# Second attention: Q of two chunks in one go on the quarters of the TensorE array

### What is the reference?

```python
def _L1_conv_ref(x, Wk, bk, Wq, bq, Wv, bv, Wr, br, head_count):
    ...
    k = jax.nn.relu(_conv1x1(x, Wk, bk).reshape(B, head_count, hk, N))
    q = jax.nn.relu(_conv1x1(x, Wq, bq).reshape(B, head_count, hk, N))
    v = _conv1x1(x, Wv, bv).reshape(B, head_count, hv, N)
    context = jnp.einsum('bhkn,bhvn->bhkv', k, v)
    attended = jnp.einsum('bhkv,bhkn->bhvn', context, q)
    agg = attended.reshape(B, Cv, H, W)
    return _conv1x1(agg, Wr, br)
...
x = x + _L1_conv_ref(_ln_c(x), L1_conv_Wk, L1_conv_bk, L1_conv_Wq, L1_conv_bq, ...)
```

### Which lines change?

Q is no longer formed for each chunk by one 128 x 128 x 512 matmul. At each odd chunk four matmuls of 64 rows x 64 columns x 512 form the Q of that chunk and of the even one before it, each on another quarter of the array: the rows are those of the upper or lower image, the columns say which of the two chunks. So one bank holds the upper image's Q of both chunks and a second bank that of the lower image. ScalarE takes one bank in the same step and the other one in the next, into buffers of their own (`qa`, `qb`), and DMAs of 64 partitions x 512 bring each half to its place in A: four of 128 KB for a pair of chunks. The normalised input `xs` has four buffers in place of two. Both halves of the K times input product share one bank (the second bank for Q was one of theirs), so that product now waits for the copy of the chunk before. At the end the DMA queue waits until all of Q has landed.

```diff
@@ -468,20 +468,24 @@
 
 
 
+
     def __init__(self, nc, m, out, e):
         self.nc, self.m, self.out, self.e = nc, m, out, e
-        self.s = m.sems("a1", *TURN_SEMS, "one", "xin0", "xin1", "xsp", "xs", "k", "q", "eq", "kb", "ekt", "kx", "kxs")
+        self.s = m.sems("a1", *TURN_SEMS, "one", "xin0", "xin1", "xsp", "xs", "k", "q", "eqa", "eqb", "qd0", "qd1", "kb", "ekt", "kx",
+                        "kxs")
         cut = Carver(m.Y)
         self.wide, self.D = P + 2, C + 1
         self.xst = [cut(CH) for _ in range(2)]
         self.side = turn_side(m, cut, self.wide)
         self.ek = [cut(CH) for _ in range(2)]
         self.ekT = [cut(CH) for _ in range(2)]
-        self.xs = [cut(CH) for _ in range(2)]
+        self.xs = [cut(CH) for _ in range(SIDES)]
         out.kx = cut(NCH * self.D)
         out.cut = cut
-        self.xsP, self.kP, self.qP = m.PS[5], m.PS[3], m.PS[6]
-        self.kxP = [m.PS[2][:, 0:self.D], m.PS[4][:, 0:self.D]]
+        late = Carver(m.Y[:, (PAIRS - 1) * HW:])
+        self.qa, self.qb = [[late(CH) for _ in range(2)] for _ in range(2)]
+        self.xsP, self.kP, self.qP = m.PS[5], m.PS[3], [m.PS[6], m.PS[2]]
+        self.kxP = [m.PS[4][:, par * P:par * P + self.D] for par in range(2)]
         self.norm = turn_norm(nc, m, self.s, self.side, m.w("eps6"))
 
     def begin(self, part, eng, s):
@@ -499,13 +503,21 @@
             sp.wait_ge(s.tok, i - 1)
         sp.dma_start(self.xst[two], m.X[:, cols(i)]).then_inc((s.xin0, s.xin1)[two], 16)
 
+    def q_home(self, sp, j):
+
+        s, A = self.s, self.m.A
+        for q, buf, there in ((slice(0, C), self.qa[j % 2], s.eqa), (slice(C, P), self.qb[j % 2], s.eqb)):
+            sp.wait_ge(there, j + 1)
+            for odd in range(2):
+                sp.dma_start(A[q, cols(2 * j + odd)], buf[odd * C:(odd + 1) * C, :]).then_inc((s.qd0, s.qd1)[j % 2], 16)
+
     def tensor(self, pe, k, u):
         nc, m, s, e, side, wide, D = self.nc, self.m, self.s, self.e, self.side, self.wide, self.D
         i, two, four, _ = chunk(k, u, 0)
         if live(i):
             pe.wait_ge(s.ekt, i + 1)
-            if after(i, 2):
-                pe.wait_ge(s.kxs, i - 1)
+            if after(i, 1):
+                pe.wait_ge(s.kxs, i)
             for t in range(T):
                 for h in range(2):
                     c = t * wide + h * (wide - D)
@@ -523,7 +535,7 @@
             for t in range(T):
                 mm = nc.tensor.transpose(self.xsP[:, t * P:(t + 1) * P], tiles(side.xT[four])[:, t, :], m.w("I"))
             mm.then_inc(s.xsp, 1)
-        i, two, _, _ = chunk(k, u, 2)
+        i, two, four, half = chunk(k, u, 2)
         if live(i):
             if isinstance(i, int) and i == 0:
                 pe.wait_ge(e.gt, NCH)
@@ -531,13 +543,22 @@
             pe.wait_ge(s.xs, i + 1)
             if after(i, 1):
                 pe.wait_ge(s.kb, i)
+            if two == 1 and after(i, 2):
+                pe.wait_ge(s.eqa, half)
+                pe.wait_ge(s.eqb, half)
             for t in range(T):
-                mm = nc.tensor.matmul(self.kP[:, t * P:(t + 1) * P], self.xs[two][:, t * P:(t + 1) * P], m.w("WK1"),
+                mm = nc.tensor.matmul(self.kP[:, t * P:(t + 1) * P], self.xs[four][:, t * P:(t + 1) * P], m.w("WK1"),
                                       start=True, stop=True)
             mm.then_inc(s.k, 1)
-            if after(i, 1):
-                pe.wait_ge(s.eq, i)
-            nc.tensor.matmul(self.qP[:, :], m.w("WQ1"), self.xs[two], start=True, stop=True).then_inc(s.q, 1)
+            if two == 1:
+                if isinstance(i, int) and i == 1:
+                    pe.wait_ge(e.xgd, (E - 2) * NCH)
+                for odd in range(2):
+                    for h in range(2):
+                        q, to = slice(h * C, (h + 1) * C), slice(odd * C, (odd + 1) * C)
+                        mm = nc.tensor.matmul(self.qP[h][to, :], m.w("WQ1")[q, h * C:(h + 1) * C],
+                                              self.xs[four - 1 + odd][q, :], start=True, stop=True)
+                mm.then_inc(s.q, 1)
         i, two, _, half = chunk(k, u, 6)
         if live(i):
             if isinstance(i, int) and i == 0:
@@ -556,16 +577,19 @@
             if after(i, 2):
                 act.wait_ge(s.kx, i - 1)
             nc.scalar.activation(self.ekT[two], self.ek[two], ACT.Relu).then_inc(s.ekt, 1)
-        i, two, _, _ = chunk(k, u, 3)
+        i, two, four, half = chunk(k, u, 3)
         if live(i):
             act.wait_ge(s.xsp, i + 1)
-            if after(i, 2):
-                act.wait_ge(s.q, i - 1)
-            nc.scalar.activation(self.xs[two], self.xsP[:, :], ACT.Copy).then_inc(s.xs, 1)
-        i, two, _, _ = chunk(k, u, 2)
-        if live(i):
-            act.wait_ge(s.q, i + 1)
-            nc.scalar.activation(m.A[:, cols(i)], self.qP[:, :], ACT.Relu, bias=m.w("bq1")).then_inc(s.eq, 1)
+            if after(i, SIDES):
+                act.wait_ge(s.q, half - 1)
+            nc.scalar.activation(self.xs[four], self.xsP[:, :], ACT.Copy).then_inc(s.xs, 1)
+        for at, bank, buf, done in ((2, self.qP[0], self.qa, s.eqa), (1, self.qP[1], self.qb, s.eqb)):
+            i, two, four, half = chunk(k, u, at)
+            if live(i) and two == 1:
+                act.wait_ge(s.q, half + 1)
+                if after(i, SIDES):
+                    act.wait_ge((s.qd0, s.qd1)[four // 2], 64 * (k + (u + at) // SIDES))
+                nc.scalar.activation(buf[four // 2], bank[:, :], ACT.Relu, bias=m.w("bq1")).then_inc(done, 1)
 
     def gpsimd(self, pool, k, u):
         i, two, four, _ = chunk(k, u, 4)
@@ -929,8 +953,13 @@
                 if s in (NCH - 8, NCH - 7):
                     second.load(sp, *divmod(s - NCH + 8, SIDES))
             steps(sp, 8, step, behind=behind)
-            for i in range(2, NCH):
-                second.load(sp, *divmod(i, SIDES))
+            for i in range(2, NCH + 6):
+                if i < NCH:
+                    second.load(sp, *divmod(i, SIDES))
+                if i >= 7 and i % 2 == 1:
+                    second.q_home(sp, (i - 7) // 2)
+            for landed in (second.s.qd0, second.s.qd1):
+                sp.wait_ge(landed, 64 * NCH // 4)
 
         @block.gpsimd
         def _(pool):

```

### What did one profiled run look like?

One profiled execution on the slowest core, in us unless ns is written; L12 is line 12 of the kernel. 1 busy time (PEld: TensorE's weight loads), 2 busy tenths in 40 slices (PEclk: granted clock), 3 DMA queues, 4 the chain that ended last, 5 costly groups with the idle time before them and its releaser, 6 DMA issues. The chain is left out here.

```text
span 791.6 us, 17233 instructions
## 1 busy us (share of the span) xinstructions
PE 686.8 (87%) x4148; PEld 397.8 (50%) x4176; DVE 646.4 (82%) x1898; ACT 472.5 (60%) x1040; POOL 449.4 (57%) x903
## 2 busy tenths in 40 slices
PE   5999999488599989999999889999986999968970
PEld 3666665224443443444433335777753455536860
DVE  4999997599778788788788777777755999978997
ACT  2666665027778778778776224666651565647980
POOL 3555553525477777677777575665530666650570
PEclk9999999599699999999999999999996999998995
DMA  5222220003444453454343321212201444420019
GB/s 178 81 67 66 69 65 1 28 1 106 133 126 137 112 134 106 133 132 131 110 130 95 97 62 53 75 73 80 80 2 63 178 185 166 179 80 1 1 55 371
DMA packets 40672, 78.00 MB, mean 99 GB/s; under 512 B 5424, under 2 KB 5552, under 8 KB 40496
## 3 DMA queue, kind: packets, MB, share of 16 engines
q1 hardware_dynamic: 40624, 77.46, 30.5%
HBM read 18.71 MB, written 16.78 MB: 45 GB/s over the span
## 5 line engine op out<-in xcount | busy, mean ns | idle before, releaser
L316 POOL TENSOR_TENSOR YA<-YA 128x512 f32<-128x512 f32 x96 | 100.1, 1042 | 110.3 <-DVE YA L303 82.9
L1168 DVE TENSOR_TENSOR YA<-PS,YA 128x512 f32<-128x512 f32 x192 | 125.3, 683 | 22.3 <-PE PS L1068 17.7
L270 DVE BATCH_NORM_STATS2 YA<-PS 128x6 f32<-128x64 f32 x768 | 109.7, 217 | 27.5 <-PE PS L262 27.5
L1088 PE MATMUL PS<-YA 128*64 128x512 f32 x512 | 123.8, 605 | 0.0
L1006 ACT ACTIVATE YA<-YA,small 64x256 f32 (+1 forms) x128 | 107.4, 839 | 4.7 <-DVE small L810 1.4
L943 POOL TENSOR_TENSOR YA<-YA 128x512 f32<-128x512 f32 x64 | 81.4, 1275 | 33.2 <-ACT YA L996 33.2
L262 PEld LDWEIGHTS PS<-W,YA 128*128 128x128 f32 x384 | 46.9, 144 | 49.6 <-issue 40.4
L262 PE MATMUL PS<-W,YA 128*128 128x128 f32 x384 | 60.0, 281 | 12.3 <-DMA YA<-x_dram 9.0
L1068 PE MATMUL PS<-YA 128*128 128x512 bf16 x171 | 62.6, 388 | 8.8 <-DVE YA L1168 3.3
L307 ACT ACTIVATE YA<-YA,W 128x8 f32<-128x8 f32 x96 | 28.5, 297 | 67.4 <-POOL YA L290 67.4
L303 DVE TENSOR_TENSOR YA<-PS,YA 128x512 f32<-128x512 f32 x96 | 65.3, 680 | 3.9 <-POOL YA L284 2.1
(11 more groups left out here) (199 smaller groups left out, 1607.9 us busy)
## 6 DMA issues: line engine op xcount, KB each, us to landing
YA<-x_dram SPq DMA_DIRECT2D x64, 256.0 KB, 2.8
X<-YA SPq DMA_DIRECT2D x64, 256.0 KB, 2.3
YA<-YA SPq DMA_DIRECT2D x128, 128.0 KB, 2.3
YA<-X SPq DMA_DIRECT2D x32, 256.0 KB, 2.3
x_scratch<-YA SPq DMA_DIRECT2D x32, 256.0 KB, 2.3
out_dram<-X SPq DMA_DIRECT2D x16, 512.0 KB, 5.0
W<-wpk_dram SPq DMA_DIRECT2D x1, 1032.0 KB, 6.2
YA<-mpk_dram SPq DMA_DIRECT2D x1, 778.0 KB, 6.0
```

The lines of the kernel that those rows point to most:

```text
L270: ins = nc.vector.bn_stats(side.st[par][:, 6 * g:6 * (g + 1)], side.tok[par][:, g * C:(g + 1) * C])
L316: nc.gpsimd.tensor_tensor(views(side.xT[four]), views(side.xT[four]), groups(side.rstd[par]), ALU.mult).then_inc(s.norm, 1)
L1088: mm = nc.tensor.matmul(moP[h * C:(h + 1) * C, :], mw("WE")[:, e * C:(e + 1) * C], xg[2 * e + h], start=False, stop=(e == E // 2 - 1), ski ...
L1168: nc.vector.tensor_tensor(xg[q], gbD[q % 2][:, :], dup[four][q % 2], ALU.mult).then_inc(s.xgd, 1)
```

### How long did it take before?

| | before |
|---|---|
| median of 3 runs | 793.92 us |
| the profiled execution | 793.35 us, span 791.6 us |
| TensorE busy | 686.8 us (87%) |
| VectorE busy | 646.4 us (82%) |
| ScalarE busy | 472.5 us (60%) |
| GpSimd busy | 449.4 us (57%) |
| matmuls of Q in the second attention (L540), 490 to 600 us | 30.7 us, 60 instructions |
| matmuls of K there (L535) | 31.8 us, 240 instructions |
| granted TensorE clock, 490 to 580 us | 1.00 |

### Faster or slower?

Run time stayed within half a per cent, down by 0.32%.

The changed kernel took 791.85 us (median of 11 runs, 789.15 to 793.04) against 793.92 us before (median of 11): the ratio is 0.9968, with a 95% interval of 0.9956 to 0.9980. By the medians it is faster by 2.1 us (by the means, which the ratio follows, by 2.5 us), where 7.5 us had been forecast. Its profiled execution took 791.85 us, with a span of 790.1 us.

A forecast was written before the change was run, and what follows sets the result against it. The prediction took TensorE to bound the second attention's steps. 10.5 us saved over fifteen pairs, less 1 us of waits and 2 us at the end, gave 7.5 us: 786.4 us, range 781.5 to 795.

The forecast's parts named there:

- the price of the quarters: Second attention: four quarter matmuls take about 0.86 us plus 0.15 us for start and end, 1.0 us per two chunks.
- nothing changes behind the stage: Stages after the second attention: not mentioned in the prediction; its sum, 10.5 - 1 - 2, has no term for them.
- TensorE sets the pace, and what it saves the step saves: Second attention: TensorE always busy in a 3.39 us step; savings shorten it until VectorE's 2.56 us and waits come close.
- Row halves run side by side like column halves: Quarter matmuls of Q: assumed parallel, four in about 0.86 us; if not, 1.72 to 2.15 us per pair.
- Fifteen pairs lie outside the experts' steps: Second attention: fifteen pairs of chunks save 0.7 us each, 10.5 us in all.
- 1 us of waits from steps that are long and short in turn: Second attention: steps alternate about 3.5 and 2.5 us; short ones lie below VectorE's work, so waits lose 1 us.
- The end costs 1.5 to 2.5 us: End of second attention: Q's second bank is taken after the last K, then a 2.3 us DMA; 1.5 to 2.5 us more.

The follow-up runs named there:

- a second set of runs: Changed kernel and kernel before, both as they are, run again: 790.92 us (median of 10) against 793.90 us (median of 13), ratio 0.9967.

### Why was the prediction wrong?

The direction was right, the size was not: 7.5 us were forecast, 2.1 us came (3.0 us in a second set of runs). 791.85 us lie inside the range given, but that range (781.5 to 795 us) reached from a gain of 12 us to a loss of 1 us.

The main cause of so small a gain is that most of what the stage gains is given back behind its last product. The stage became 7.1 us shorter (107.39 to 100.31 us, from its first turn back to its last copy), and then 2.8 us went to the wait until Q's DMAs have been issued and have landed, 1.5 us to the stretch with the first stores in linear_apply, and between 0.1 and 1.2 us to the recurrence, most of it to a longer stretch at the lower TensorE clock. With the wait for landing alone moved to linear_apply the kernel took 788.72 us, 4.9 us under the kernel before; in its profile the stage behind began 1.54 us sooner by that, and 1.25 us more were saved ahead of the recurrence, as the load of code met no early store.

Against the forecast two steps failed most: the price of the quarters, too low by 2.0 us over the stage, and that nothing changes behind the stage, a term put at nothing without a reason, which cost 1.6 to 2.7 us. Point by point:

- **TensorE sets the pace, and what it saves the step saves.** Right. In the middle of the stage it was busy 10.00 of 10 us before and after, at clock 1.00; only near the stage's start and end it now waits, some 0.2 us at a time.
- **Row halves run side by side like column halves.** Right. The four quarters had a busy time of 1.09 us, and with all four issued twice two steps took 0.86 us longer, as much as one whole Q held TensorE before. The Trainium skill has this in "TensorEngine Tiling (Array Packing)", section "Key Properties": different tiles work in parallel; the runs agree, with the 0.86 us.
- **Four quarters cost 1.0 us per pair.** This step failed in its size: they cost 1.17 us. With two whole matmuls in the same place, which hold TensorE for 1.72 us (from 533.86 to 535.58 us in that kernel), two steps took 6.84 us, with quarters 6.29, and 1.72 less 0.55 is 1.17. The rows show where it lies: 1.02 us from the first quarter to the turn; the K before it holds TensorE 0.99 us (524.00 to 524.99) where it was 0.89 ahead of two whole matmuls; and the turn behind it 0.59 us (526.01 to 526.60) and not 0.53. About 0.3 us are so paid for going into the quarters and out of them, not 0.15. The Trainium skill, "TensorEngine Tiling (Array Packing)", section "Key Properties", says that a change of tiling mode drains the engine; the longer K ahead, by 0.10 us, agrees with that. The longer turn behind, by 0.06 us, is no sign of it, since the same turn takes 0.59 us behind K as well (531.27 to 531.86 in the kernel with two whole matmuls), where the mode stays the same.
- **Fifteen pairs lie outside the experts' steps.** This was a miscount: the trace has sixteen, since all 32 matmuls of Q of the kernel before start between 485.11 and 587.84 us, behind the experts. At 0.7 us each sixteen would have given 11.2 us and not 10.5, so the miscount hid a part of the error in the price.
- **1 us of waits from steps that are long and short in turn.** The size was nearly right (1.4 us: with the pairing of chunks kept and two whole matmuls in place of the quarters the stage took 108.82 us, against 107.39 before), the reason was not: between 493 and 570 us TensorE waited for no engine; the turn in a step without Q costs 0.06 us more, some 0.9 us in all, and the rest lies in the first steps and the last. Of the 9.5 us forecast for the stage (10.5 less 1), 7.1 came: 8.5 by the quarters less 1.4 by the pairing.
- **The end costs 1.5 to 2.5 us.** This term was too small: it cost 2.8 us (3.12 against 0.31 us from the last copy to the reduction). The forecast had the bank (until 583.13 us) and the landing (2.3 us), but not that SP issues two DMAs one behind the other first (until 584.44 us; the second lands 2.3 us after its issue at 583.85), nor the 0.5 us from there to the reduction. With the wait for landing gone 1.58 us were left. The forecast also misread a row: the last copy of the kernel before started 1.4 us after ScalarE's last relu did, and ended 1.64 us after it (589.48 to 591.12 us); that is too little to explain the miss.
- **Behind the stage nothing changes.** This step failed. The prediction took the lead at the stage's end for a lead at the kernel's end, without saying so. From the reduction to the recurrence were 124.72 and 125.13 us in two profiles of the kernel before, 126.74 and 126.03 us in two of the changed one. In both of the latter the first store to the scratch took 3.9 and 3.8 us to land (2.5 us before), with a load of code in flight beside it, and VectorE waited 1.90 and 1.73 us for it (0.57 and 0.46 before). That made the way from the reduction to VectorE's third sum 21.01 and 20.86 us long, against 19.58 us in both profiles of the kernel before. Where that load fell ahead of the first store, in the kernel with the moved wait, VectorE waited 0.24 us there and the way was 19.62 us. That the load is what slows the store is argued from such coincidences, many of them (below); it was not made to move by itself, and why it falls at another time in each kernel stays open. The last part, the recurrence, differs by as much between two executions of the changed kernel (76.67 and 75.52 us, nearly all of it in steps at the lower clock) as between the two kernels (76.67 and 75.45 us), so no part of it can be put down to the change.

Together: 2.4 us less in the stage, 0.8 us more at its end, 1.5 us at the stores and 0.1 to 1.2 us in the recurrence are 4.8 to 5.9 us, and by the medians 5.4 us are missing (4.5 us in the second set).

### What carries over to other kernels?

Four f32 matmuls of 64 x 64 on the array's quarters cost here as much as one whole one of the same 512 columns plus about 0.3 us for each visit, so gather many of them into one visit: eight in a visit cost only 0.86 us more than four. Results that come home by DMA put the issue of the last ones and their landing behind the last product: wait for them where they are first read (1.54 us here). Issuing the last ones sooner should help too, but was not tried. A lead won in the middle of a kernel is to be read again at each later stage boundary, since it may run into other transfers there, and two profiles of each kernel tell what of a small difference is chance.

### What did the runs show of the hardware?

- In the seven profiles linear_apply has 448 stores of 256 KB. Those without a load of code (8 or 16 KB, on queues 8 and 14) in flight beside them, or less than 0.5 us before them, landed in 2.05 to 2.53 us. 29 took over 2.6 us, up to 4.5 us, and each of these had such a load. Not every load costs something: in the kernel before one fell at 622.7 us, and a store issued at 622.9 landed in 2.4 us. In the kernel with paired chunks and whole matmuls the load came at 614.3 us; the store that took 4.5 us was issued at 612.79, and VectorE waited 0.69 us for it.
- At the start of the recurrence TensorE worked at a granted clock of 0.50 (the lower level, 1.2 of 2.4 GHz). Ahead of it lie two idle stretches of TensorE, of 2.76 and 3.06 us in both kernels, with 1 us of small matmuls or less between them. In a profile of the kernel before the clock was 1.00 until 714 us and fell in the second stretch; in one of the changed kernel it fell in the first (0.91 in the mean from 708 to 710 us, 0.50 behind). The steps became fast 4.5 us after the recurrence's first matmul in the first of these and 5.5 us after it in the other; in second profiles three slow steps came before and not four or five. Each slow step costs about 0.4 us more.
- The same turn of four matmuls holds TensorE 0.53 us behind a whole Q and 0.59 us behind K or behind quarters. The trace shows its first weight load 0.4 us ahead of its matmuls in the first case (522.11 against 522.53 us in the kernel before) and together with them in the other (526.01 and 526.01 us in the changed one).
